# Attention tiles of four heads of four batches, with softmax work moved between VectorE and GpSimd

### What is the reference?

```python
def attention(q, k, v, src_mask, dam, zero_pad, gammas):      # q, k, v: b h 64 16
    scores = jnp.einsum('bhqd,bhkd->bhqk', q, k) / math.sqrt(dk)
    sc = jax.nn.softmax(jnp.where(dam[None], scores, NEG), axis=-1)
    sc = sc * smb * damb                                       # the two masks
    distcum = jnp.cumsum(sc, axis=-1)
    disttot = jnp.sum(sc, axis=-1, keepdims=True)
    pos = abs(k - q)
    dist = jnp.sqrt(jnp.clip((disttot - distcum) * pos, 0.0, None))
    te = jnp.clip(jnp.exp(dist * -softplus(gammas)), 1e-05, 100000.0)
    scores = jnp.where(masks, scores * te, NEG)
    scores = jax.nn.softmax(scores, axis=-1)
    return jnp.einsum('bhqk,bhkd->bhqd', scores, v)
# a layer: k = q = x @ kW.T + kb, v = values @ vW.T + vb, attention, @ oW.T + ob, layernorm,
# and in layers 0 and 2: relu(x @ w1.T + b1) @ w2.T + b2, layernorm
```

### What was edited?

A tile now holds four heads of four batches: partitions are the queries of 2 batches, columns 2 batch pairs (j) times 4 heads times 64 keys. `t % 2` names the half of the heads. The scores of two tiles are computed together, at every other step, into both banks: tile x contracts over rows x*64 to x*64+63 of `kh` and `kx` alone, so `kx` has half its size, and the mask is added through 64 rows of `twins`, an identity placed four times. The first softmax's sum is one VectorE reduction of 512 columns in place of three GpSimd additions and a VectorE reduction of 64. The subtraction of the second maximum (`shift2`) goes from VectorE to GpSimd, one step later in its list. The values, the decay and the output are indexed to match. The lists of each step and `SCHEDULE` are set anew; `keep_raw` now runs in the tile's own step.

```diff
@@ SCHEDULE: 26 entries become 24 lines; jobs are the same, parts differ @@
...
@@ TensorE @@
             def scores(i, layer, c, t):
+                if t % 2:
+                    return
                 n = tile_no(i, layer, c, t)
-                after(pe, raw_done, n + 1 - 2)
+                after(pe, raw_done, n)
...
-                nc.tensor.matmul(psS[t % 2][:], identb[:], mask_bias[:, layer], start=True, stop=False, skip_group_check=True)
-                for b in range(BT):
-                    tok = slice((t * BT + b) * S, (t * BT + b + 1) * S)
-                    last = nc.tensor.matmul(psS[t % 2][b * S:(b + 1) * S, :], kh[:, layer, tok], kx[layer][:, :, tok],
-                                            start=False, stop=True, skip_group_check=True)
-                last.then_inc(scores_ready, 1)
+                for x in range(2):
+                    half, own = halves(x)
+                    nc.tensor.matmul(psS[x][:], twins[half], over_batches(mask_bias[half, layer, own]),
+                                     start=True, stop=False, skip_group_check=True)
+                for j in range(BT):
+                    for b in range(BT):
+                        first_token = (t * BT + j * BT + b) * S
+                        tok = slice(first_token, first_token + S)
+                        for x in range(2):
+                            half, _ = halves(x)
+                            last = nc.tensor.matmul(psS[x][b * S:(b + 1) * S, j * HP * S:(j + 1) * HP * S], kh[half, layer, tok],
+                                                    kx[layer][half, :, tok], start=False, stop=True, skip_group_check=True)
+                            if (j, b) == (BT - 1, BT - 1):
+                                last.then_inc(scores_ready, 1)
+            def over_batches(ap):
+                return ap.unsqueeze(1).to_broadcast([S, BT, HP * S])
+            def halves(x):
+                return slice(x * S, (x + 1) * S), slice(x * HP * S, (x + 1) * HP * S)
             def step(i, r):
                 jobs(i, PARTS * r)
+                stage(i, r, 0, causal)
                 stage(i, r, 3, logitsT)
                 jobs(i, PARTS * r + 1)
+                jobs(i, PARTS * r + 2)
                 stage(i, r, -1, scores)
-                stage(i, r, 0, causal)
-                jobs(i, PARTS * r + 2)
                 stage(i, r, 3, weighted)
@@ ScalarE @@
             def step(i, r):
                 stage(i, r, 2, roots)
-                stage(i, r, 1, keep_raw)
                 jobs(i, PARTS * r)
                 stage(i, r, 2, decays)
+                norms(i, PARTS * r + 1)
+                stage(i, r, 0, exp1)
+                jobs(i, PARTS * r + 1)
+                stage(i, r, 0, keep_raw)
                 norms(i, PARTS * r)
-                jobs(i, PARTS * r + 1)
-                norms(i, PARTS * r + 1)
+                jobs(i, PARTS * r + 2)
                 stage(i, r, 3, probs)
-                stage(i, r, 0, exp1)
-                jobs(i, PARTS * r + 2)
                 stage(i, r, 1, logs)
                 norms(i, PARTS * r + 2)
@@ VectorE @@
             def den1_of(i, layer, c, t):
-                dve.wait_ge(tree_step, over(tile_no(i, layer, c, t), 3))
-                nc.vector.tensor_reduce(den1[:, t], tree[2][:], AX_X, ALU.add).then_inc(den1_done, 1)
+                dve.wait_ge(exp1_done, tile_no(i, layer, c, t) + 1)
+                nc.vector.tensor_reduce(den1[:, t], per_head(E[t][:, 0:H * S]), AX_X, ALU.add).then_inc(den1_done, 1)
             def step(i, r):
                 stage(i, r, 1, scan)
+                norms(i, PARTS * r + 1, 2, scale)
                 stage(i, r, 0, max1)
+                stage(i, r, 0, shift1)
                 stage(i, r, 1, den1_of)
-                stage(i, r, 0, shift1)
+                stage(i, r, 4, rden2_of)
+                norms(i, PARTS * r, 2, scale)
+                norms(i, PARTS * r, 2, affine)
+                stage(i, r, 4, attend)
                 stage(i, r, 1, rden1_of)
...
                 stage(i, r, 2, logits)
                 stage(i, r, 2, max2)
-                stage(i, r, 2, shift2)
...
@@ GpSimd @@
+            def shift2(i, layer, c, t):
+                pool.wait_ge(max2_done, tile_no(i, layer, c, t) + 1)
+                nc.gpsimd.tensor_tensor(per_head(W[t][:]), per_head(W[t][:]), over_keys(neg2[:, t]), ALU.add).then_inc(shift2_done, 1)
             def step(i, r):
                 stage(i, r, 2, distances)
-                stage(i, r, 1, sums(0))
-                stage(i, r, 1, sums(1))
-                stage(i, r, 1, sums(2))
+                stage(i, r, 3, shift2)
                 stage(i, r, 1, decayed)
```

More of the change, by code:

```diff
@@ L51 @@
 SCHEDULE = {
[L52 to L60, removed]
+    0: [('acc', 0, -1, 0)],
+    1: [('acc', 0, -1, 1), ('acc', 0, -1, 2)],
+    2: [('ff2', 0, -1, 0)],
+    3: [('attT', 1, -1, 0)],
+    4: [('var', 0, -1, 2)],
+    5: [('proj', 1, -1, 0)],
+    6: [('key', 1, 0, 0)],
+    8: [('value', 0, 0, 0), ('value', 1, 0, 0)],
+    9: [('attT', 2, -2, 0)],
+    10: [('var', 1, -1, 1), ('proj', 2, -2, 0)],
+    13: [('var', 2, -2, 1)],
+    14: [('value', 2, -1, 0)],
+    17: [('ff1', 2, -2, 0)],
+    18: [('key', 2, -1, 0), ('ff1', 2, -2, 1)],
+    19: [('ff1', 2, -2, 2)],
+    20: [('acc', 2, -2, 0), ('acc', 2, -2, 2)],
+    21: [('ff1', 2, -2, 3)],
+    23: [('acc', 2, -2, 1)],
+    24: [('ff2', 2, -2, 0)],
+    25: [('attT', 0, 0, 0), ('var', 2, -2, 2)],
+    26: [('proj', 0, 0, 0)],
+    28: [('var', 0, 0, 1)],
+    29: [('key', 0, 1, 0)],
+    33: [('ff1', 0, 0, 0)],
+    34: [('ff1', 0, 0, 1), ('ff1', 0, 0, 2), ('ff1', 0, 0, 3)],
 }
@@ L200, in build @@
         identf = sb("identf", [P, P])
-        identb = sb("identb", [P, P], BF16)
+        twins = sb("twins", [P, P], BF16)
         mask_bias = sb("mask_bias", [P, L, H * S], BF16)
@@ L220, in build @@
         kh = sb("kh", [P, L, TOK])
-        kx = [sb(f"kx{n}", [P, H, TOK]) for n in range(L)]
+        kx = [sb(f"kx{n}", [P, HP, TOK]) for n in range(L)]
         vx = [sb(f"vx{n}", [P, BB, HP, VW]) for n in range(L)]
@@ L226, in build @@
         PT = [sb(f"PT{n}", [P, HP, P]) for n in range(2)]
-        tree = [sb(f"tree{n}", [P, H, n]) for n in (32, 16, 8)]
         neg1 = sb("neg1", [P, TB, H])
@@ L231, in build @@
         neg2 = sb("neg2", [P, TB, H])
-        rden2 = sb("rden2", [P, TB, HP, 2])
+        rden2 = sb("rden2", [P, TB, H])
         att = sb("att", [P, L, TB, D])
@@ L276, in build @@
         raw_done = sem("raw_done")
-        tree_step = sem("tree_step")
         den1_done = sem("den1_done")
@@ L366, in step @@
                                 rows = slice(h * DK, (h + 1) * DK)
-                                sp.dma_start(kx[layer][rows, h, :], kh[rows, layer, :]).then_inc(kx_filled[layer], 16)
+                                sp.dma_start(kx[layer][rows, h % HP, :], kh[rows, layer, :]).then_inc(kx_filled[layer], 16)
                     for _, kind, layer, c, which in jobs_in(part, 2):
@@ L423, in scores @@
                         pe.wait_ge(mask_ready, BT * (layer + 1))
-                nc.tensor.matmul(psS[t % 2][:], identb[:], mask_bias[:, layer], start=True, stop=False, skip_group_check=True)
-                for b in range(BT):
-                    tok = slice((t * BT + b) * S, (t * BT + b + 1) * S)
-                    last = nc.tensor.matmul(psS[t % 2][b * S:(b + 1) * S, :], kh[:, layer, tok], kx[layer][:, :, tok],
-                                            start=False, stop=True, skip_group_check=True)
-                last.then_inc(scores_ready, 1)
+                for x in range(2):
[12 more added lines that the diff above has]
+                                last.then_inc(scores_ready, 1)
             def causal(i, layer, c, t):
                 n = tile_no(i, layer, c, t)
+                x = t % 2
+                half, own = halves(x)
                 pe.wait_ge(shift1_done, n + 1)
-                nc.tensor.matmul(psS[t % 2][:], identb[:], causal_bias[:, BMASK[layer]], start=False, stop=True,
+                nc.tensor.matmul(psS[x][:], twins[half], causal_bias[half, BMASK[layer]], start=False, stop=True,
                                  skip_group_check=True).then_inc(causal_ready, 1)
@@ L453, in weighted @@
                         last = nc.tensor.matmul(psO[b * S:(b + 1) * S, g * VW:(g + 1) * VW],
-                                                PT[t % 2][:, g, b * S:(b + 1) * S], vx[layer][:, t * BT + b, g, :],
+                                                PT[t % 2][:, g, b * S:(b + 1) * S], vx[layer][:, (t // 2) * HP + (g // 2) * BT + b, (t % 2) * 2 + g % 2, :],
                                                 start=True, stop=True)
@@ L627, in job @@
                             nc.scalar.copy(
-                                vx[layer][e * S:(e + 1) * S].rearrange("p (t b) g c -> p t b g c", b=BT)[:, :, b, :, e * DK:(e + 1) * DK],
```

(44 more changed lines are left out.)

### What does the profiler show before the change?

How to read it: one execution, slowest core, us unless ns; L and a number is a source line. 1 busy time by engine, 2 the same in 40 slices (tenths; PEclk the granted TensorE clock), 3 DMA queues, 4 the chain that set the end, 5 groups by cost and what they waited for, 6 DMA issues and landing times.

```text
span 1267.3 us, 23594 instructions
## 1 busy us (share of the span) xinstructions
PE 1105.0 (87%) x6654; PEld 512.4 (40%) x6654; DVE 1100.3 (87%) x2041; ACT 1003.1 (79%) x1845; POOL 904.8 (71%) x993
## 2 busy tenths in 40 slices
PE   3677789999899989989898998989999998999866
PEld 3233344444444444444444444444443444444422
DVE  5676999989898998989899998989899898989561
ACT  2566888888888888888888888888887888888652
POOL 4655978877776877867777787777787687878260
PEclk8779999999999999999999999999999999999977
DMA  5000010100010000000000010001000001000000
GB/s 125 13 17 17 20 25 9 34 17 25 20 30 17 17 27 15 25 23 27 17 26 24 8 32 18 25 18 32 17 20 23 15 25 25 27 18 18 5 13 8
DMA packets 25112, 28.89 MB, mean 23 GB/s; under 512 B 10564, under 2 KB 12532, under 8 KB 25076
## 3 DMA queue, kind: packets, MB, share of 16 engines
q1 hardware_dynamic: 20424, 26.89, 7.9%
q10 hardware_dynamic: 4652, 1.57, 0.7%
HBM read 10.87 MB, written 4.98 MB: 13 GB/s over the span
## 4 chain that ended last, share of the span: by engine, by line
PE 31%; DVE 24%; issue 15%; ACT 14%; POOL 9%; DMA 4%; SPq 2%; DVEq 0%; POOLq 0%; ACTq 0%
POOL tree L928 7%; PE psJ L506 6%; DVE W L756 5%; PE psS L427 5%; DVE neg L777 4%; DVE W L773 4%; PE psJ L497 4%; ACT vx L627 3%; DMA xT<-in_x 3%; DVE E L748 3%; DVE neg L741 3%; PE psO L453 2%; PE psJ L470 2%; PE psT L382 2%; POOL W L943 2%
## 5 line engine op out<-in xcount | busy, mean ns | idle before, releaser
L928 POOL TENSOR_TENSOR tree<-tree 128x128 f32<-128x128 f32 (+1 forms) x384 | 306.6, 799 | 30.1
L936 POOL TENSOR_TENSOR W<-W,decay 128x512 f32<-128x512 f32 x192 | 243.8, 1270 | 75.1 <-DVE W L756 75.1
L756 DVE TENSOR_TENSOR_SCAN W<-E,keep 128x512 f32<-128x512 f32 x192 | 279.0, 1453 | 5.2 <-ACT E L578 5.2
L928 POOL TENSOR_TENSOR tree<-E 128x256 f32<-128x256 f32 x192 | 150.5, 784 | 157.9 <-ACT E L578 156.3
L943 POOL TENSOR_TENSOR W<-W,rden 128x512 f32<-128x512 f32 x192 | 200.1, 1042 | 50.2 <-DVE rden L766 47.1
L427 PE MATMUL psS<-kx,kh 128*64 128x512 f32 x768 | 214.6, 638 | 0.0
L578 ACT ACTIVATE E<-E 128x512 f32<-128x512 f32 x192 | 120.5, 628 | 68.2 <-DVE E L748 67.9
L589 ACT ACTIVATE W<-W,small 128x512 f32<-128x512 f32 x192 | 138.4, 721 | 38.1 <-POOL W L943 36.5
L382 PE MATMUL psT<-identf,W 128*128 128x128 f32 x768 | 124.9, 287 | 40.9 <-DVE W L781 40.9
L773 DVE SCALAR_TENSOR_TENSOR W<-psE,raw 128x512 f32<-128x512 f32 x192 | 130.7, 681 | 30.6 <-ACT psE L601 30.3
L453 PEld LDWEIGHTS psO<-vx,PT 128*64 128x64 f32 x3072 | 107.9, 140 | 112.7 <-issue 92.8
(11 more groups left out here) (105 smaller groups left out, 1630.6 us busy)
## 6 DMA issues: line engine op xcount, KB each, us to landing
kx<-kh SPq DMA_DIRECT2D x384, 32.0 KB, 1.9
xT<-in_ctx SPq DMA_DIRECT2D x16, 256.0 KB, 2.6
xT<-in_x SPq DMA_DIRECT2D x16, 256.0 KB, 2.6
out<-outT SPq DMA_DIRECT2D x16, 256.0 KB, 2.0
skew<-hidden ACTq DMA_DIRECT2D x1, 768.0 KB
hT<-skew ACTq DMA_DIRECT2D x2, 384.0 KB, 5.6
kx<-in_L_xattn_w SPq DMA_DIRECT2D x1, 512.0 KB, 4.2
w1T<-in_L_xattn_w SPq DMA_DIRECT2D x1, 512.0 KB, 5.7
```

The costliest lines, as they stand in the source:

```text
L756: nc.vector.tensor_tensor_scan(W[t][:, ::-1], E[t][:, 1:H * S + 1][:, ::-1], keep[:, BMASK[layer]][:, ::-1], 0.0, ALU.add, ALU.mult).then_ ...
L928: nc.gpsimd.tensor_tensor(tree[k][:], src[:, :, 0:half], src[:, :, half:2 * half], ALU.add).then_inc(tree_step, 1)
L936: nc.gpsimd.tensor_tensor(W[t][:], W[t][:], decay[:, layer], ALU.mult).then_inc(decay_done, 1)
```

### What were the times without the change?

| | |
|---|---|
| median of the runs | 1269.37 us |
| the profiled execution's own time | 1269.45 us |
| its span | 1267.3 us |
| busy TensorE matmul | 1105.0 us (87%) |
| busy VectorE | 1100.3 us (87%) |
| busy ScalarE | 1003.1 us (79%) |
| busy GpSimd | 904.8 us (71%), of it 457.1 us in the three sums of L928 |
| granted TensorE clock, mean | 0.96 |
| matmul, VectorE, ScalarE busy from 60 to 150 us | 68.67, 68.45, 61.17 us of 90 |

### Faster or slower?

Change in run time: +3.6%.

The changed kernel takes 1314.82 us (median of four runs, 1312.9 to 1316.65) against 1270.05 us for the kernel before. The ratio is 1.0355, with a 95% interval of 1.0331 to 1.0379. The profiled execution took 1316.65 us, with a span of 1314.7 us.

A forecast was written before the change was run, and what follows sets the result against it. VectorE was taken as the first limit, 5.6 us busy of a 6.06 us tile, TensorE close behind. A step near 5.78 us gave 1269 minus 192 times 0.28, or 1215 us, range 1182 to 1256.

The forecast's parts named there:

- VectorE loses 0.27 us per tile: VectorE drops second shift (0.75 us) and short reduction (0.21), gains a 512-column reduction (0.69): net 0.27 us less per tile.
- All of that lies on the engine that sets the step: VectorE, busy 370.07 of 400 us, sets the step, so its whole saving counts: 52 us over 192 tiles.
- The row halves overlap, and TensorE loses 0.55 us of scores and 0.19 of masks: TensorE's score products: row halves overlap like column halves, saving some 0.55 us per tile in scores, 0.19 in masks.
- the stated way to a slower kernel: TensorE's eight pair products run one after another, about 1 us more per tile, near 1355 us; slower overall 0.14.
- GpSimd takes the shift for 1.04 us: GpSimd swaps three sums for the second shift at 1.04 us, its other broadcast operation's price, moving further off the path.
- The chain through the one pair of banks fits into a step, so VectorE's idle time stays near 0.45 us: Shift, causal mask, raw copy, next scores: about 4.4 us without jobs, over 6 with two; VectorE idle 0.45 or slightly less.

### Why was the prediction wrong?

The prediction was 1215 us, faster; the kernel took 1314.82 us, 3.6% slower than 1270.05.

**The main cause: the scores of a pair come at the end of a round trip.** The two PSUM banks of scores now belong to one pair, so the next pair's scores must stand behind the last tile's causal mask in TensorE's in-order list, and that mask waits for VectorE's first shift. Transposes and up to three jobs stand in between. VectorE then waits for the scores before its next maximum: 83.8 us from 400 to 1000 us, 0.87 us per tile, where the kernel before waited 1.4 us in all. Only 17.4 of the 83.8 us lie behind pairs for which the copy of the raw scores out of the shared banks came last; 66.3 us lie behind pairs whose banks were free before TensorE's list got to the scores. That a list in this order is enough to slow the kernel is shown: with causal mask, transposes and jobs put ahead of the next scores in the kernel before, and nothing else changed, the time went from 1268.41 to 1395.68 us. That the wait comes even without shared banks is shown too: with the changed kernel's scores made tile by tile, each into a free bank, but still in this order, VectorE waited 1.6 us at each step (1.75 us at every second step in the changed kernel), and the time was 1449.38 us. What is not shown is the reverse: no run took the round trip out of the changed kernel and got the time back.

Step by step:

- *VectorE loses 0.27 us per tile.* Right in direction and too small: its busy time went from 5.61 to 5.09 us per tile. The scan alone fell from 1.45 to 1.22 us, because GpSimd's three sums no longer run beside it.
- *All of that lies on the engine that sets the step.* Wrong. With the two moves alone (the sum to VectorE, the second shift to GpSimd) in the kernel before, VectorE's busy time fell to 5.39 us per tile and the time rose by 1.3%, to 1282.82 us: VectorE's idle time took it up. TensorE stayed at 5.5 us per tile, and its transposes waited 34.0 us of 600 for the slower shift on GpSimd, where they had waited 17.5 us for VectorE's; which of the two decided is not shown. That TensorE's work was on the path is shown from the other side: half of the score products left out of the kernel before took 17 us off (1251.09 against 1267.81 us).
- *The row halves overlap, and TensorE loses 0.55 us of scores and 0.19 of masks.* Right: 16 records of a pair ran in 1.09 us, and scores and masks fell by 0.57 and 0.17 us per tile. So the stated way to a slower kernel, no overlap, did not occur. But TensorE's busy time stayed at 533.22 / 96 = 5.55 us per tile: the granted clock fell from 0.99 to 0.91, and other products took longer, the first feed-forward product 0.69 us per record instead of 0.52.
- *GpSimd takes the shift for 1.04 us.* It took 1.89 us, next to VectorE's scan. In the changed kernel this is off the path (transposes waited 2.7 us for it in the whole run); in the kernel before with the moves alone it was not (34.0 us of 600).
- *The chain through the one pair of banks fits into a step, so VectorE's idle time stays near 0.45 us.* This is the step that failed most. The mechanism was named, about 4.4 us without jobs and over 6 with two, and then given no price. The count was not the fault: a trip with three jobs at full clock took 6.22 us from shift to next maximum. But it has to fit into the work that VectorE has between these two ends, 4.24 us there, and not into a whole step, so VectorE waited 1.98 us. Idle time was 1.16 us per tile, 0.71 more than forecast, while busy time was 0.24 less. The step came out at 6.25 us instead of 5.78: 0.47 times 192 tiles is 90 of the 100 us between forecast and measurement.

**How much is the clock?** It stretches the same trip. With the same three kinds of job between mask and scores, VectorE waited 1.98 us where the granted clock was 1.00, and 3.29 us where it had fallen to 0.56 and TensorE had also stood waiting 2.27 us for value copies ahead of the mask. With five unused products per step put in only to keep TensorE busy, the clock went back to 0.99 and the wait for scores fell from 0.87 to 0.65 us per tile, so three quarters of it come without a low clock. The other quarter is not shown to be the clock's alone, since VectorE then waited more elsewhere and its idle time rose from 1.16 to 1.27 us per tile. The time did not fall (1329.82 us), but the added products take 0.97 us per tile themselves, so what the clock is worth alone is not settled. The Trainium skill, "TensorE: Matmul & The Clock Gate", in "What's actually happening", says that the gate's default state is the throttled one and that activity releases it. This trace agrees as far as the fall came behind a stretch in which TensorE was busy 0.76 of 2.5 us. But a pause alone does not decide it: in the kernel before with the moves alone TensorE was busy only 0.41 us from 565 to 567.5 us, and the granted clock stayed at 1.00. Nor did activity bring it back at once everywhere: in the changed kernel without pairing, TensorE was busy throughout from 742.5 to 752.5 us at the lower level.

**What stays open.** Taking back pairing, lists and table together, with the new tiles kept, gave 1352.78 us and not the old time. VectorE's wait for scores fell there from 0.87 to 0.32 us per tile. So the pairing is not simply the loss: without it the new tiles are worse still, with TensorE at half clock for 10 us at a time though busy throughout, as behind a wait of 1.72 us for an input transfer. The clock may be all of the 70 us by which this is slower than the moves alone: an estimate from the mean of 0.94 is 72 of 600 us at half speed, or 36 us of work not done, 0.39 us per tile, and the step is 0.40 us longer (6.52 against 6.12), while the scores and masks took only 0.06 us more. Whether that time lay on the path, why the clock falls there, and what the new tiles would cost at a full clock, no run isolates. Two other rearrangements made other in-order lists wait: the changed kernel with scores tile by tile ahead of the mask took 1647.52 us, and with the pair's scores ahead of the jobs 1516.19 us. In the second VectorE's wait for scores fell to 0.43 us per tile, but the scores then waited for the raw copy, 50.7 us of 600.

### What carries over to other kernels?

When a change takes the second buffer from a stage, write down the whole loop through every engine's list, with all that stands in between in program order, and put a price on it: what the loop takes beyond the work that the waiting engine has between its two ends, here 6.22 us against 4.24, and not against the whole step. Before counting a saving on the busiest engine, ask whether the second-busiest, here at 92% as well, lets it through: one run with the saving alone tells. In a software pipeline of in-order lists, moving one stage in one list can make other lists wait, so a list is judged only together with the others.

### What did the runs show of the hardware?

GpSimd's pass over two SBUF operands and VectorE's scan do not run side by side at full speed: the one that starts first keeps its time, and the other takes 0.7 to 0.9 us longer. In the kernel with the moves alone, GpSimd's shift and VectorE's scan, from the timeline of all engines:

```profile
705.19 1.04 POOL L922 TENSOR_TENSOR W<-W,neg 128x512 f32<-128x512 f32 x1 [3.00 <-DVE neg L773]
...
707.19 1.22 DVE L752 TENSOR_TENSOR_SCAN W<-E,keep 128x512 f32<-128x512 f32 x1
...
712.26 1.22 DVE L752 TENSOR_TENSOR_SCAN W<-E,keep 128x512 f32<-128x512 f32 x1
...
712.43 1.89 POOL L922 TENSOR_TENSOR W<-W,neg 128x512 f32<-128x512 f32 x1 [0.70 <-DVE neg L773]
```

And the other way round, in the unpaired kernel with the old lists:

```profile
706.58 1.04 POOL L943 TENSOR_TENSOR W<-W,neg 128x512 f32<-128x512 f32 x1 [0.70 <-DVE neg L784]
...
706.74 1.96 DVE L763 TENSOR_TENSOR_SCAN W<-E,keep 128x512 f32<-128x512 f32 x1 [0.25 <-ACT E L589]
```

Alone the shift takes 1.04 us and the scan 1.22. Started 0.17 us behind the scan, the shift takes 1.89; started 0.16 us behind the shift, the scan takes 1.96. The Trainium skill, "SBUF — State Buffer", in "Who interferes with whom", says that a VectorE instruction with two SBUF inputs contends with a GpSimd instruction that reads SBUF, and that issue order decides who blocks; these rows agree on who waits. The forecast's price of 1.04 us was of a pass that ran beside VectorE work reading PSUM or a single SBUF operand.
